# A four-layer graph network on one core: four sections between the two halves of the graphs merged into three

### What does this kernel compute?

```python
x = layernorm(x + (adj / clip(rowsum(adj), 1)) @ x)             # MEAN
x = layernorm(x + (adj @ x) @ W1.T)                             # LINEAR
# CHEB0, CHEB1, CHEB2: powers of L = I - d * adj * d, d = rowsum(adj) ** -0.5
x = layernorm(x + sum_k T_k(L) @ x @ W2[k] + b2)                # T_0 .. T_3, Chebyshev
x = layernorm(x + adj @ (x @ W3) + b3)                          # CONV
```

### Which lines change?

Sections 8 to 11 hold the same seven products in another grouping. MEAN 5 moves into the section of MEAN 4 and CHEB2 3; CONV 1, MEAN 6 and CONV 2 make one section, and all three are folded in it; MEAN 7 and CONV 3 follow in a section in which MEAN 7 alone is folded. Every later section's number falls by one. The list JOBS_IN, by which VectorE's transposes go to sections, is untouched. At the start, nine more transposes of the unit matrix are run between the two blocks that TensorE turns first.

```diff
-    ([(MEAN, 4), (CHEB2, 3)], [(MEAN, 4), (CHEB2, 3)], [((MEAN, 4),), ((CHEB2, 3),)]),
-    ([(MEAN, 5), (CONV, 1)], [(MEAN, 5)], [((MEAN, 5),)]),
-    ([(MEAN, 6), (CONV, 2)], [(MEAN, 6), (CONV, 1)], [((MEAN, 6), (CONV, 1))]),
-    ([(MEAN, 7), (CONV, 3)], [(MEAN, 7), (CONV, 2)], [((MEAN, 7), (CONV, 2))]),
+    ([(MEAN, 4), (MEAN, 5), (CHEB2, 3)], [(MEAN, 4), (MEAN, 5), (CHEB2, 3)], [((MEAN, 4), (MEAN, 5)), ((CHEB2, 3),)]),
+    ([(CONV, 1), (MEAN, 6), (CONV, 2)], [(CONV, 1), (MEAN, 6), (CONV, 2)], [((CONV, 1), (MEAN, 6)), ((CONV, 2),)]),
+    ([(MEAN, 7), (CONV, 3)], [(MEAN, 7)], [((MEAN, 7),)]),
     ([(LINEAR, 4), (LINEAR, 5)], [(LINEAR, 4), (CONV, 3), (LINEAR, 5)], [((LINEAR, 4), (LINEAR, 5)), ((CONV, 3),)]),
...
             turn_half(0, 0)
             turn_half(0, 1)
-            keep_busy(4)
+            keep_busy(13)
             turn_half(1, 0)
             turn_half(1, 1)
```

### What did one profiled run look like?

The page is one execution under the profiler, slowest core; times in us unless marked ns, Lnnn a source line. Parts: engine busy times, 40 slices in busy tenths (PEclk is TensorE's granted clock), DMA queues, the critical chain, the costliest instruction groups (busy, mean ns, idle before and its releaser), DMA issues.

```text
span 242.7 us, 6748 instructions
## 1 busy us (share of the span) xinstructions
PE 229.9 (95%) x2935; PEld 115.3 (47%) x2935; DVE 134.7 (56%) x256; ACT 64.9 (27%) x115; POOL 97.6 (40%) x99
## 2 busy tenths in 40 slices
PE   7799999989999999999999999999999999989970
PEld 7655855454353444535533443554343544354450
DVE  0257877878593637856867766887211213021673
ACT  2435623232221111113022123424122111111430
POOL 1102352598465002245274485787200043113583
PEclk9999999999999999999999999999999999999997
DMA  7997781994008698870000000110000000000014
GB/s 244 382 354 224 257 140 39 207 210 93 0 27 177 153 167 186 187 157 25 25 3 1 0 17 29 46 46 0 3 0 0 3 3 3 0 5 0 3 45 132
DMA packets 39661, 21.80 MB, mean 90 GB/s; under 512 B 19376, under 2 KB 37840, under 8 KB 39632
## 3 DMA queue, kind: packets, MB, share of 16 engines
q1 hardware_dynamic: 38736, 20.94, 34.6%
q10 hardware_dynamic: 832, 0.39, 0.6%
q0 software_dynamic: 64, 0.03, 0.1%
HBM read 19.27 MB, written 2.10 MB: 88 GB/s over the span
## 4 chain that ended last, share of the span: by engine, by line
PE 89%; DMA 3%; DVE 2%; issue 1%; POOL 1%; SPq 1%; ACT 1%; POOLq 0%; ACTq 0%
PE pt L608 62%; PE two_banks L655 12%; PE pt L594 5%; PE two_banks L546 4%; DMA a_rows<-in_adj_dram 3%; PE two_banks L669 2%; PE two_banks L635 1%; DVE y L926 1%; POOL rstd L1124 1%; PE pt L731 1%; PE two_banks L619 1%; DVE var_eps L932 1%; ACT square L801 1%; SPq L467 1%; PE two_banks L558 1%
## 5 line engine op out<-in xcount | busy, mean ns | idle before, releaser
L1124 POOL TENSOR_TENSOR rstd<-var_eps,minus_half 128x8 f32<-128x8 f32 x31 | 51.3, 1667 | 120.1 <-DVE var_eps L939 68.1
L608 PE MATMUL pt<-at,z 128*64 128x512 f32 x384 | 85.3, 595 | 0.0
L608 PEld LDWEIGHTS pt<-at,z 128*64 128x64 f32 x384 | 26.7, 137 | 50.2 <-issue 49.8
L608 PE MATMUL pt<-at,xf 128*64 128x512 f32 x208 | 47.0, 596 | 0.0
L778 ACT ACTIVATE pt_sb<-pt 128x512 f32<-128x512 f32 x27 | 16.1, 595 | 59.9 <-PE pt L608 59.9
L965 DVE TENSOR_TENSOR z<-two_banks,inv_sum 128x512 f32<-128x512 f32 x16 | 10.6, 685 | 34.9 <-PE two_banks L655 18.5
L608 PEld LDWEIGHTS pt<-at,xf 128*64 128x64 f32 x208 | 14.3, 137 | 26.2 <-issue 25.7
L608 PE MATMUL pt<-at,centred 128*64 128x512 f32 x112 | 25.6, 598 | 0.0
L891 DVE STREAM_TRANSPOSE at<-a_rows 128x512 f32<-128x512 f32 x36 | 23.2, 686 | 3.8 <-DMA a_rows<-in_adj_dram 3.8
L801 ACT ACTIVATE square<-y 128x512 f32<-128x512 f32 x23 | 14.4, 633 | 28.3 <-DVE y L916 14.7
L778 ACT ACTIVATE power_t<-pt 128x512 f32<-128x512 f32 x16 | 9.6, 597 | 42.0 <-PE pt L608 41.9
(11 more groups left out here) (97 smaller groups left out, 227.3 us busy)
## 6 DMA issues: line engine op xcount, KB each, us to landing
a_rows<-in_adj_dram SPq DMA_DIRECT2D x5, 1024.0 KB, 8.5
a_rows<-in_adj_dram SPq DMA_DIRECT2D x20, 256.0 KB, 6.0
a_rows<-in_adj_dram SPq DMA_DIRECT2D x32, 128.0 KB, 3.6
a_rows<-in_adj_dram SPq DMA_DIRECT2D x4, 512.0 KB, 5.8
centred<-in_x_dram SPq DMA_DIRECT2D x11, 128.0 KB, 6.4
out_dram<-z SPq DMA_DIRECT2D x7, 128.0 KB, 2.8
out_dram<-z SPq DMA_DIRECT2D x12, 64.0 KB
centred<-in_x_dram SPq DMA_DIRECT2D x10, 64.0 KB
```

Source lines behind the costliest of these rows:

```text
L608: last = nc.tensor.matmul(pt[n % 2][g * feat:(g + 1) * feat, :], source[:, g * tiles + c, :], at[q % AT_SLOTS][:, g, c, :], start=(c == 0) ...
L1124: nc.gpsimd.tensor_tensor(cols_of(rstd, q), cols_of(var_eps, q), minus_half[:, :], ALU.pow)\
```

### What were the times without the change?

| what | value |
|---|---|
| median of 3 executions | 243.69 us (242.73 to 246.11) |
| the profiled execution, its time and its span | 244.52 us, 242.7 us |
| PE (TensorE) busy | 229.9 us, 95% of the span |
| DVE (VectorE) busy | 134.7 us, 56% |
| POOL (GpSimd) busy | 97.6 us, 40% |
| ACT (ScalarE) busy | 64.9 us, 27% |
| chain that ended last | PE 89%, DMA 3%, DVE 2% |
| mean granted clock of PE | 0.993; digit 9 in 39 of 40 slices, 7 in the last, where PE's busy digit is 0 |

### Faster or slower?

The kernel now needs 3.8% more time.

| | before | after |
|---|---|---|
| median | 243.21 us (4 executions, 242.56 to 246.11) | 251.75 us (4 executions, 251.47 to 251.9) |
| ratio, 95% interval | | 1.0376 [1.0335, 1.0418] |
| span of the profiled execution | 242.7 us | 249.9 us |
| PE busy | 229.9 us, 95% | 231.2 us, 93% |
| mean granted clock of PE | 0.993 | 0.975 |

The changed kernel is slower by 8.5 us.

What follows compares the result with a forecast made beforehand. TensorE was taken to bound the kernel: 243.7 - 0.1 + 7.9 = 251.5 us without loss of clock, about 253 to 255 with it; predicted 253.0 us, between 250.3 and 256.0, chance of slower 0.93.

Steps and rivals of the forecast that it cites:

- The chain: Merged section's folds and normalisations on VectorE: 10.45 us, then 0.7 us for the last transpose, ending about 10.6 us after MEAN 7 starts.
- the list of transposes goes by section number: VectorE's last two transposes stay in the tenth section, which MEAN 7 now follows directly; before, a section lay between.
- the old chain of two normalisations: Before the change, from filled banks at 136.13 us to the second normalisation's end at 144.38 us: 8.25 us.
- a stall of 7.9 us in two pieces: In MEAN 7, whose third and fourth quarters need the late transposes: TensorE waits about 7.9 us.
- transposes that are on time: Other case at MEAN 7: VectorE finishes both transposes when asked for, giving 243.5 us; chance of within 2% 0.05.
- Nothing gave it back: From MEAN 7's stall to the kernel's end TensorE is full, so the 7.9 us are not recovered.
- The clock: In MEAN 7's hole: if it falls, half or one product at half speed costs 1.7 to 3.5 us more.
- The nine transposes at the start: Between the first two blocks: about 1.2 us, inside a 1.71 us wait for a load, so they cost nothing.
- what the merge gives: In the regrouped sections: one turn from products to folds and back goes, worth about 0.1 us.

### Why was the prediction right, and which of its steps were off?

**Main cause.** The changed kernel takes 251.75 us instead of 243.21 us because the product MEAN 7 waits for VectorE's last two transposes. With these two moved one section earlier, and all else of the change kept, it took 242.67 us, against 242.48 us of the kernel before in the same comparison (ratio 1.001 [0.9974, 1.0045]). Two parts make up the loss on TensorE: 7.85 us by which the waits hold MEAN 7 up (7.4 us of it stand as idle in the list of waits), and 1.8 us of slower matmuls in and behind its last quarter. Their sum is above the 8.5 us between the medians; what comes off it is named below where the runs show it.

**The chain was forecast step by step, and the trace has it so.** The prediction said that the list of transposes goes by section number and stays put while the product moves one section closer, so that a section's length of slack goes. It added one residual of 0.6 us and one power of 1.6 us to the old chain of two normalisations, and so put the end of the last transpose 10.6 us after the start of MEAN 7. Measured: 134.66 to 145.05 us, 10.39 us. It forecast a stall of 7.9 us in two pieces. Measured: CONV 3, the product behind MEAN 7, started 8.73 us late, of which the last quarter of MEAN 7 at the slower clock is 1.76 - 0.88 = 0.88 us, so 7.85 us come from the two waits. For transposes that are on time the prediction gave 243.5 us (its own terms, 243.7 - 0.1, make 243.6); with both moved it was 242.67 us.

**Nothing gave it back.** TensorE was said to be full from there to the end. From LINEAR 4, the first product behind the stretch, to the last instruction the kernel took 97.95 us after and 98.46 us before, and TensorE's rows in between agree to 0.02 us but for one hole that the kernel before has at 214.65 us.

**The clock.** The prediction left open whether it would fall in the hole, at 1.7 to 3.5 us. It fell, but not in the first of the two waits: it was 1.00 between 136 and 142 us, when TensorE worked 1.68 of 6 us, and 0.50 between 142 and 148 us, the lower of its two levels (1.2 of 2.4 GHz). The third quarter of MEAN 7, between the waits, still took 1.08 us in its row and the fourth 1.97 us. With the hole filled by transposes of the unit matrix the clock stayed at 1.00, the waits ended at the same places, and from the start of MEAN 7 to the end of CONV 3 it took 1.81 us less, at the lower edge of the forecast. The Trainium skill, "TensorE: Matmul & The Clock Gate", section "HAM oscillation — how this bites in real kernels", tells of the same thing in a loop that waits for loads: the pause lets the clock drop, and the next matmuls start at half rate. This trace agrees for the second wait (0.50 behind it), with a wait for another engine in place of a load.

**Off: the start.** The nine transposes at the start were said to cost and to gain nothing. Put alone into the kernel before, they made it 0.37% faster [0.04%, 0.70%], about 0.9 us, and by which way is open. That may be one reason why 253.0 us was 1.3 us too high; the kernel before had also been taken at 243.7 us, and came out at 243.2 us.

**Off: what the merge gives.** It was put at 0.1 us and the trace shows 0.26 us over the four sections. In the profiled execution this was more than taken back by a hole of 1.03 us inside the last fold of the first merged section, which no semaphore explains and which cost 1.34 us; the kernel before has holes of this kind in other places. In the same session, the kernel with the nine transposes and no merge took 240.86 us, and the one with the nine, the merge and both late transposes moved took 242.67 us. So the merge itself may cost something, up to a microsecond or two, rather than give 0.1 us; the latter's profile shows the merged sections at 34.11 us instead of 33.33 us, with such a hole in them. The intervals of the two ratios to the kernel before, [0.993, 0.9996] and [0.9974, 1.0045], overlap a little, so this stays open.

**No gain was there to be had.** The seven products and seven folds are the same in both kernels, and before, TensorE went through them without a wait. Merging sections could only change which wait ends last.

### What carries over to other kernels?

When work is regrouped by position in a list, look for every other list that goes by the same position: here a list of another engine's side work stayed put, and its consumer moved towards it by a whole section. Put side work that a later product needs ahead of the section's dependent chain, or a section earlier; moving two transposes brought 251.75 us down to 242.67 us, level with the kernel before. And price a hole on TensorE with what comes behind it: here the lower clock added 1.8 us to 7.85 us.

### What did the runs show of the hardware that was not expected?

The length of a wait alone did not tell whether the clock would fall in it. The table of stretches in steps of 1 us, first for the changed kernel, then for the one with only one of the two transposes left late:

```profile
141.00:142.00 1.00, 0.73 (x4) 0.00 (x0) 0.23 (x1) 0.00 (x0) 1.00 (x1) 0.99 0.00 0
142.00:143.00 1.00, 0.00 (x0) 0.00 (x0) 0.69 (x1) 0.00 (x0) 1.00 (x2) 0.50 0.76 218
...
139.00:140.00 1.00, 0.00 (x0) 0.00 (x0) 1.00 (x3) 0.00 (x0) 1.00 (x1) 0.61 0.00 0
140.00:141.00 1.00, 0.60 (x2) 0.29 (x4) 0.98 (x2) 0.00 (x0) 1.00 (x2) 0.50 0.00 0
```

In the changed kernel a wait of 4.06 us, up to 140.66 us, passed at the full clock, which fell only about 142 us, in the second wait. In the other it fell between 139 and 140 us, inside a single wait of 3.20 us, and the product behind took 5.47 us instead of 3.54 us.

TensorE stands still now and then inside a run of matmuls that waits for nothing. In all four profiles of kernels with the merged sections one such hole, of 0.73 to 1.03 us, lies at the same instruction, behind the 18th of 32 matmuls of one fold, also where VectorE's work around it differs. In the kernel before there are two, of 0.72 us at 48.49 us and 1.10 us at 214.65 us, and with nine more transposes at its start there was none:

```profile
49.20 2.32 PE L594 MATMUL pt<-at,xf 128*64 128x256 f32 x18 [0.72 <-issue]
...
215.76 0.33 PE L655 MATMUL two_banks<-w_power,pt_sb 64*64 64x64 f32 x5 [1.10 <-issue]
```

The Trainium skill, "Runtime: NRT & Kernel Launch", section "Instruction fetch mechanics", says that an engine's instruction memory is refilled in blocks by its own DMA queue, and calls the cost of going from one block to the next mostly hidden. That the places move when instructions are added fits refills, and the profile has a queue for instructions with 23 packets; but no run here shows that a refill was late. No packet of that queue moves within the hole at 121.20 us after the change, nor within either hole of the kernel before. The cause of the holes stays open.
